# Adaptive layer norm, windowed attention and a mixture of experts on one core: last scatters behind the selects, row numbers made at once, expert weights and final inputs loaded in smaller portions, an opening split over two DMA queues

## The chip, the cores and the metric

The kernel runs on 1 core of a Trainium2 chip. The metric is the device time of one execution in microseconds; the time before is the median of 3 runs. PE is TensorE, DVE VectorE, ACT ScalarE, POOL GpSimd, SP the engine that mostly issues DMAs; SPq and ACTq are their issuing queues.

## What is computed

`x` is 32 batches of 256 tokens of 128 features, in float32. A conditioning vector per batch gives six rows (shift, scale and gate for both halves).

```python
mod = (silu(c) @ wmod).reshape(32, 6, 1, -1)
sa, ca, ga, sb, cb, gb = (mod[:, i] for i in range(6))
ga = (2 * (ga >= 0) - 1) * maximum(abs(ga), 0.25)      # gb the same
h = layernorm(x) * (1 + ca) + sa
x = x + ga * attention(h)
h = layernorm(x) * (1 + cb) + sb
x = x + gb * experts(h)

# attention: 16 heads of 8 features
q, k, v = (h @ W.T + b).reshape(b, 16, 256, 8)
mask = (j >= i - 128) & (j < i + 128)
probs = softmax(where(mask, q @ k.T, 0.0) * 8 ** -0.5)
out = (probs @ v).transpose(0, 2, 1, 3).reshape(b, 256, 128)

# experts: 8 experts, the best 2 per token, hidden size 512
gate = softmax(h @ w_gate.T)
score, idx = top_k(gate, 2)
y_e = gelu(h @ W1[e] + b1[e]) @ W2[e] + b2[e]          # exact gelu
out = sum over the 2 chosen e of score_e * y_e
```

## The kernel before

Attention works through 16 chunks of two batches (`CHUNKS`, index T in the code), each of 8 groups (`CG`) of four heads: 128 groups G in all, four per batch B. A group is one slot of a pipeline that every engine has as an unrolled loop (`over_groups`, 128 + 15 slots); in slot G an engine does parts of several groups. s is the slot within its chunk, j within its batch.

For a group, TensorE makes the scores of four heads (`scores`, L1427 and the mask at L1430) in two PSUM banks pS1a and pS1b; VectorE takes row maxima (`maxima`, L1013) and writes their negative as `nshift` (L1067). TensorE adds it to the queries (pB, L1478 and L1481), ScalarE copies the result (`q_shift`, L1268), TensorE makes shifted scores (L1442), ScalarE their exponentials (`probs`, L1257), POOL clears what lies outside the window with two selects (L763, L765), TensorE weighs the values (pO, L1463), ScalarE copies that (`oT`, L1319) and TensorE turns it back (L1523). Per batch follow the sums of what the mask left out (`head_sums`, L421 to L426, with the mask matmuls L1536), the reciprocal `rden` (L1057), the gated residual (`result`), the second layer norm (`batch_power` on POOL, L688), `row_terms`, the logits, the two best experts, each token's row in its expert's region (`places` to `rows_i`) and its gate (`gates`). POOL then scatters the rows of the batch with indirect DMAs to `x_expert` in HBM (`scatter_rows`, L749), four per batch.

Keys and queries of a chunk take a way through HBM, issued by SP: `flat` is written to `flats`, read back as `compact` (eight DMAs), split by ScalarE into `high` (`round_high`, L1216) and by VectorE into `low` (L868), written as `images`, and read into `k_diag` and `q_pack` (four DMAs each). SP's slot also loads x, values (`v_slot`, L494), residual rows and conditioning rows, and stores `x_mid`. SP runs in order, so a wait of one of these holds all behind it. In the opening it also writes `mod_rows` (L557) and waits until that landed; ScalarE's first exponential waits for the same semaphore `s_mod`. In slots 6 to 13 SP runs `late_load(e)` for the eight experts: a pad write to `x_expert` and the loads of w1, w2 and b2.

After the last group VectorE builds a table of 71 expert steps (21 small operations, L1101 to L1129). Each step takes 256 rows of one expert: SP reads the row number from the table and loads `xs`, TensorE turns it (L1563), makes the hidden layer (L1577), ScalarE the gelu (L1334), TensorE the output (L1595), VectorE adds b2 (`y_sum`, L1173) and copies the weights of a later step into `w_ring` (L1140), ScalarE scales (L1341) and POOL scatters to `y_token` (L806). SP puts the final inputs between the loads of steps 4 to 11:

```python
for half in range(2):
    for u in range(SU):
        tile_load(1 + half, u)
        for t in range(2 * (SU * half + u), 2 * (SU * half + u) + 2):
            sp.dma_start(fin_x[:, t, :, :], x_mid_wide[t]).then_inc(s_fx, 16)
    sp.dma_start(fin_gb[...], gb_half[half, 5]...).then_inc(s_fx, 16)
```

At the end the two results per token are added and the output written.

## Time and profile before

| | us |
|---|---|
| median of 3 runs | 1108.02 (1107.98 to 1108.72) |
| the profiled execution, its own time | 1111.1 |
| its span | 1109.0 |
| PE busy | 987.2 (89%) |
| DVE busy | 720.4 (65%) |
| POOL busy | 695.3 (63%) |
| ACT busy | 681.8 (61%) |

The mean granted TensorE clock is 0.956 of 2.4 GHz. The DMA engines moved 147.45 MB, 133 GB/s on average. Times inside the trace count from the start of the span. A row of a timeline gives the start, how long it took, engine, line, operation and tiles, and in brackets how long the engine was idle before it and what released it.

### The profile page before, as it was taken

Reading aid. Unit: us, or ns where it says so; the run is one execution under the profiler, and the core shown is the slowest. Engines: PE = TensorE matmul, PEld = TensorE weight load, DVE = VectorE, ACT = ScalarE, POOL = GpSimd, SP = SyncE. Lnnn points to the kernel's source line nnn. Section 1 sums busy time; section 2 is a strip of 40 time slices with the busy share of each in tenths; the row PEclk is TensorE's granted clock in tenths of the full one; section 3 lists DMA queues with packets and bytes.
Section 4 is the critical chain, followed back from the end, with each engine's and each line's share of the span. In section 5 each row is a group of like instructions: output and inputs, shape, how many; then the busy total and the mean of one; then the engine's idle time right before and its main releaser. Section 6 shows DMA issues by size and latency. Waiting matters only on the chain.

```text
span 1109.0 us, 26485 instructions
## 1 busy us (share of the span) xinstructions
PE 987.2 (89%) x7913; PEld 776.3 (70%) x7913; DVE 720.4 (65%) x2392; ACT 681.8 (61%) x1709; POOL 695.3 (63%) x972
## 2 busy tenths in 40 slices
PE   5388879999999999999999999972789999999967
PEld 2266667777777777777777777751689999988942
DVE  3365657777787777777778778756455555555525
ACT  3166757777777777777877876762346556555510
POOL 9224467777777877877877878865245555554520
PEclk9588989999999999999999999995899999999989
DMA  3779857567567576576486476111652222222148
GB/s 80 176 155 222 188 134 171 139 155 169 127 175 160 125 184 156 106 198 153 103 197 150 111 189 138 50 41 41 175 138 67 69 72 69 67 69 67 57 158 318
DMA packets 334251, 147.45 MB, mean 133 GB/s; under 512 B 212602, under 2 KB 297924, under 8 KB 334148
## 3 DMA queue, kind: packets, MB, share of 16 engines
q1 hardware_dynamic: 323012, 124.11, 47.8%
q0 software_dynamic: 8640, 17.84, 4.7%
q10 hardware_dynamic: 2496, 4.23, 1.0%
q8 instruction: 52, 0.85, 0.3%
q14 instruction: 51, 0.42, 0.1%
HBM read 80.92 MB, written 65.13 MB: 132 GB/s over the span
## 4 chain that ended last, share of the span: by engine, by line
POOL 37%; issue 31%; DMA 13%; PE 9%; SPq 4%; DVE 3%; ACT 1%; POOLq 1%; DVEq 0%; ACTq 0%
POOL x_expert L749 11%; DMA y_token<-y_out,dest 7%; POOL probs L765 6%; POOL probs L763 3%; POOL y_token L806 3%; PE pO L1595 2%; POOL o_tmp L421 2%; POOL h2f L431 2%; POOL h_rows L436 2%; DMA fin_y<-y_token 2%; POOL h2f L454 2%; POOL x_res L458 2%; POOL h2f L449 2%; DMA flats<-flat 1%; SPq L507 1%
## 5 line engine op out<-in xcount | busy, mean ns | idle before, releaser
L806 POOL DMA_INDIRECT y_token<-y_out,dest x142 | 146.5, 1032 | 142.4 <-DVE row_gate L1157 73.9
L1013 DVE TENSOR_REDUCE row_max<-pS1a 128x2 f32<-128x512 f32 x256 | 174.9, 683 | 64.2 <-PE pS1a L1430 63.1
L1013 DVE TENSOR_REDUCE row_max<-pS1b 128x2 f32<-128x512 f32 x256 | 174.4, 681 | 64.3 <-PE pS1b L1430 62.0
L763 POOL TENSOR_SCALAR_AFFINE_SELECT probs<-probs 128x512 f32<-128x512 f32 x128 | 99.2, 775 | 142.5 <-ACT probs L1257 142.1
L1257 ACT ACTIVATE probs<-pS2b 128x512 f32<-128x512 f32 x256 | 155.3, 607 | 26.0 <-PE pS2b L1442 25.8
L1257 ACT ACTIVATE probs<-pS2a 128x512 f32<-128x512 f32 x256 | 153.5, 600 | 4.5 <-DMA mod_rows<-mod_sb 4.0
L1427 PE MATMUL pS1a<-k_diag,q_pack 128*128 128x256 f32 x512 | 131.7, 339 | 21.3 <-DMA q_pack<-images 17.0
L1595 PEld LDWEIGHTS pO<-w_ring,hidT 128*128 128x128 f32 x1136 | 135.8, 192 | 16.4 <-issue 13.5
L1595 PE MATMUL pO<-w_ring,hidT 128*128 128x128 f32 x1136 | 140.9, 277 | 6.2 <-DVE y_sum L1173 6.2
L749 POOL DMA_INDIRECT x_expert<-h_rows,row_i x120 | 122.7, 1022 | 33.6 <-issue 33.6
L1463 PE MATMUL pO<-probs,v_slot 128*32 128x256 f32 x2048 | 138.9, 389 | 4.9 <-issue 4.9
L1442 PE MATMUL pS2b<-q_shift,k_diag 128*128 128x256 f32 x512 | 125.8, 327 | 6.9 <-ACT oT L1319 4.2
L1427 PEld LDWEIGHTS pS1a<-k_diag,q_pack 128*128 128x128 f32 x512 | 80.0, 194 | 67.4 <-issue 57.3
L1341 ACT ACTIVATE y_out<-y_sum,row_gate 128x128 f32<-128x128 f32 x142 | 49.2, 394 | 122.1 <-DVE y_sum L1173 122.1
L1442 PE MATMUL pS2a<-q_shift,k_diag 128*128 128x256 f32 x512 | 120.6, 317 | 2.8 <-ACT probs L1257 2.8
L1427 PE MATMUL pS1b<-k_diag,q_pack 128*128 128x256 f32 x512 | 114.1, 305 | 1.1 <-DVE row_max L1013 0.5
L1427 PEld LDWEIGHTS pS1b<-k_diag,q_pack 128*128 128x128 f32 x512 | 80.0, 193 | 22.5 <-issue 12.3
L1463 PEld LDWEIGHTS pO<-probs,v_slot 128*32 128x32 f32 x2048 | 54.0, 110 | 54.4 <-issue 19.8
L1268 ACT ACTIVATE q_shift<-pB 128x256 fp32r<-128x256 f32 x128 | 49.4, 386 | 68.9 <-PE pB L1481 68.8
L1442 PEld LDWEIGHTS pS2b<-q_shift,k_diag 128*128 128x128 f32 x512 | 80.1, 197 | 10.5 <-ACT probs L1257 5.6
L1140 DVE COPY w_ring<-experts 128x1156 f32 x71 | 54.4, 766 | 46.0 <-issue 30.6
L1442 PEld LDWEIGHTS pS2a<-q_shift,k_diag 128*128 128x128 f32 x512 | 79.8, 196 | 3.7 <-ACT probs L1257 3.3
(240 smaller groups left out, 2161.3 us busy)
## 6 DMA issues: line engine op xcount, KB each, us to landing
images<-high SPq DMA_DIRECT2D x64, 256.0 KB, 3.4
k_diag<-images SPq DMA_DIRECT2D x64, 192.0 KB
q_pack<-images SPq DMA_DIRECT2D x64, 192.0 KB
xs<-x_expert SPq DMA_DIRECT2D x71, 130.0 KB, 2.2
flats<-flat SPq DMA_DIRECT2D x32, 256.0 KB
compact<-flats SPq DMA_DIRECT2D x128, 64.0 KB, 2.6
images<-low SPq DMA_DIRECT2D x32, 256.0 KB, 2.6
fin_y<-y_token SPq DMA_DIRECT2D x16, 512.0 KB, 5.8
```

What stands on the lines that cost most here:

```text
L749: pool.indirect_dma_start(x_expert[:, :], bass.IndirectOffsetOnAxis(ap=row_i[:, B % RING, k, e:e + 1], axis=0), token_rows(B)[:, e, k, :], ...
L763: pool.affine_select(out=pr[:, :, P:2 * P], in_=pr[:, :, P:2 * P], compare_op=ALU.is_ge, fill=0.0, base=0, pattern=[[0, HG], [-1, P]], cha ...
L765: pool.affine_select(out=pr[:, :, 2 * P:3 * P], in_=pr[:, :, 2 * P:3 * P], compare_op=ALU.is_ge, fill=0.0, base=-1, pattern=[[0, HG], [1, P]],
L806: pool.indirect_dma_start(y_token[:, :], bass.IndirectOffsetOnAxis(ap=dest[:, (u - 1) % SU, k:k + 1], axis=0), y_out[:, (u - 1) % 2, k, :] ...
L1013: dve.tensor_reduce(row_max[:, g % 2, h, :], pS1[h % 2][:, :].rearrange("p (k j) -> p k j", k=NBLK), AX_X, ALU.max).then_inc(s_red, 1)
L1140: dve.tensor_copy(w_ring[:, r, :], experts[:, bass.ds(e, 1), :].rearrange("p o n -> p (o n)")).then_inc(s_w, 1)
L1257: act.activation(probs[:, g % 2, h, :], pS2[h % 2][:, :], ACT.Exp).then_inc(s_exp, 1)
L1268: act.activation(q_shift[:, (g - 1) % 2, :], pB[:, 0:S], ACT.Copy).then_inc(s_qscp, 1)
L1427: pe.matmul(pS1[h % 2][:, k * S:(k + 1) * S], q_pack[:, par, s, k * P:(k + 1) * P], k_diag[:, par, h, s, :], start=(k == 0), stop=False, s ...
L1442: last = pe.matmul(pS2[h % 2][:, k * S:(k + 1) * S], k_diag[:, g2 // CG, h, g2 % CG, k * P:(k + 1) * P], q_shift[:, g % 2, :], start=True, ...
L1463: last = pe.matmul(pO[SLOT * h:SLOT * h + SLOT, 0:S], v_slot[:, g3 // CG, k, g3 % CG, h, :], probs[:, (g - 3) % 2, h, k * S:(k + 1) * S], ...
L1595: last = pe.matmul(pO[:, k * E:(k + 1) * E], hidT[:, q, c, k * P:(k + 1) * P], w, start=(c == 0), stop=(c == HC - 1))
```

## The change

1. *Opening.* The first x chunk is loaded first; cond, wmod, bv and the weights get semaphores of their own; ScalarE issues the loads of the weights and biases. The shift and scale columns of the first half have their own bank, and TensorE's modulation rows (two matmuls to pS1) come behind the first projection. POOL takes `layer_power` between its memsets. Flat and compact of the first chunk's queries go through ScalarE's queue, with the four `mark_ones` between them. The first reads of `k_diag` and `q_pack` are split into the first quarter (two groups, semaphore `s_first`) and the rest.
2. *Expert weights.* The pad writes stay in slots 1 to 11 (`pad_region`); w1, w2 and b2 of expert e go to slot 5 of chunk e + 2.
3. *VectorE's slot.* The reciprocal `rden` comes behind the fourth maximum and nshift; after the last group a batch's row numbers and gates are made in the slot of its places, ahead of `head_sums`.
4. *POOL's last scatters.* None stands between the last selects; those of a batch follow as its rows are made.
5. *Expert steps.* The first row number is read from the table ahead of the wait for the scatters; two `fin_x` loads stay in steps 4 to 11, the other fourteen are issued one per four steps.

```diff
         def _(sp):
-            for n, w in enumerate((wk, wq, wv)):
-                sp.dma_start(w_nat[:, n, :], w).then_inc(s_ld, 16)
-            ...
             load_x_at(0, 0)
+            sp.wait_ge(s_pool0, 1)
+            sp.dma_start(c_in[0:NB, :], cond).then_inc(s_cond, 16)
+            sp.dma_start(wmod_sb[:, :, :], ...).then_inc(s_wmod, 16)
             load_x_at(1, 1)
...
-                if isinstance(it, int) and it == 0 and 6 <= g < 6 + NE:
-                    late_load(g - 6)
+                if G in (1, 2, 3, 6, 7, 9, 10, 11):
+                    pad_region((1, 2, 3, 6, 7, 9, 10, 11).index(G))
...
                 if ahead and s == 5:
                     store_v(T + 2)
+                if s == 5 and 2 <= T < 2 + NE:
+                    late_load(T - 2)
                 if ahead and s == 6:
                     write_flat(T + 2, 0)
...
             sp.wait_ge(s_tab, TAB_STEPS)
-            sp.wait_ge(s_sc, 16 * NB * NBLK * TOPK)
             def tile_load(it, u):
...
                 row = sp.value_load(table[0:1, 0, bass.ds(st, 1)], ...)
+                if isinstance(it, int) and st == 0:
+                    sp.wait_ge(s_sc, 16 * NB * NBLK * TOPK)
...
             for half in range(2):
                 for u in range(SU):
                     tile_load(1 + half, u)
-                    for t in range(2 * (SU * half + u), 2 * (SU * half + u) + 2):
-                        sp.dma_start(fin_x[:, t, :, :], x_mid_wide[t]).then_inc(s_fx, 16)
                 sp.dma_start(fin_gb[...], ...).then_inc(s_fx, 16)
+                sp.dma_start(fin_x[:, CHUNKS - 2 + half, :, :], x_mid_wide[CHUNKS - 2 + half]).then_inc(s_fx, 16)
             with sp.Fori(3, STEPS // SU) as it:
                 for u in range(SU):
                     tile_load(it, u)
+                sp.dma_start(fin_x[:, bass.ds(it - 3, 1), :, :]..., x_mid_wide[bass.ds(it - 3, 1)]...).then_inc(s_fx, 16)
...
 # VectorE
-                if j == 0 and live(B - 4, NB):
+                if G <= GROUPS and j == 0 and live(B - 4, NB):
                     rows_i(B - 4, (B - 4) % RING)
                     gates(B - 4)
...
-                if j == 3 and G >= GROUPS and live(B - 1, NB):
-                    head_sums(dve, B - 1)
...
                 if j == 3 and live(B - 3, NB):
                     rows_f(B - 3)
                     gate_inverse(B - 3)
+                if j == 3 and G > GROUPS and live(B - 3, NB):
+                    rows_i(B - 3, (B - 3) % RING)
+                    gates(B - 3)
+                if j == 3 and G >= GROUPS and live(B - 1, NB):
+                    head_sums(dve, B - 1)
...
 # ScalarE
+            act.dma_start(flats[1]..., flat[:, 1, :, :]).then_inc(s_fw[1], 16)
+            act.wait_ge(s_one, 1)
+            mark_ones(act, 0)
+            act.wait_ge(s_fw[1], 16)
+            for a in range(QUADS):
+                rows = slice(HG * D * a, HG * D * a + HG * D)
+                act.dma_start(compact[rows, 1, :, :, :]..., flats[1][...]).then_inc(s_cin[1], 16)
             normalise(1, 1, range(NT))
```

SP in the opening, from the first chunk's flats to its last reads of keys and queries. Before:

```order
L500 DMA flats<-flat 128x4x128 [waits s_flatk]
L500 DMA flats<-flat 128x4x128 [waits s_flatq]
L483 DMA v_rows<-v_tok 128x4x128 [waits s_v]
L507 DMA compact<-flats 32x16x32 [waits s_fwk]
L507 DMA compact<-flats 32x16x32 x3
L507 DMA compact<-flats 32x16x32 [waits s_fwq]
L507 DMA compact<-flats 32x16x32 x3
...
L528 DMA k_diag<-images 24x4x512 [waits s_diag0,s_imgk]
L528 DMA k_diag<-images 24x4x512 x3
L535 DMA q_pack<-images 24x4x512 [waits s_imgq,s_pool0]
L535 DMA q_pack<-images 24x4x512 x3
```

and after:

```order
L499 DMA flats<-flat 128x4x128 [waits s_flatk]
L506 DMA compact<-flats 32x16x32 [waits s_fwk]
L506 DMA compact<-flats 32x16x32 x3
L482 DMA v_rows<-v_tok 128x4x128 [waits s_v]
...
L546 DMA k_diag<-images 24x512 [waits s_diag0,s_imgk]
L546 DMA k_diag<-images 24x512 x3
L551 DMA q_pack<-images 24x512 [waits s_pool0,s_imgq]
L551 DMA q_pack<-images 24x512 x3
L554 DMA k_diag<-images 24x3x512 x4
L557 DMA q_pack<-images 24x3x512 x4
```

The query's flat and compact have left SP's queue, and eight small reads stand ahead of the eight large ones.

VectorE in the first slot of a chunk (here a chunk that comes after the opening; `mean_off` belongs to the next x, `rden` is the reciprocal that waits for `s_f2`, POOL's `o_rows`). Before:

```order
L1041 TENSOR_SCALAR e_arg<-nshift 128x4x2x4 [waits s_f1,s_nm]
L1013 TENSOR_REDUCE row_max<-pS1a 128x2 [waits s_s1]
L1057 RECIPROCAL rden<-o_rows 128x32 [waits s_f2]
L1013 TENSOR_REDUCE row_max<-pS1b 128x2 [waits s_s1]
L1067 SCALAR_TENSOR_TENSOR nshift<-row_max,nfloor 128x4x2 [waits s_earg,s_qs,s_red]
L852 SCALAR_TENSOR_TENSOR mean_off<-mean_var,rstd 128x4 [waits s_rstd]
```

and after:

```order
L1061 TENSOR_SCALAR e_arg<-nshift 128x4x2x4 [waits s_f1,s_nm]
L1035 TENSOR_REDUCE row_max<-pS1a 128x2 [waits s_s1]
L1035 TENSOR_REDUCE row_max<-pS1b 128x2 [waits s_s1]
L1086 SCALAR_TENSOR_TENSOR nshift<-row_max,nfloor 128x4x2 [waits s_earg,s_qs,s_red]
L1091 RECIPROCAL rden<-o_rows 128x32 [waits s_f2]
L865 SCALAR_TENSOR_TENSOR mean_off<-mean_var,rstd 128x4 [waits s_rstd]
```

The reciprocal moved behind the fourth maximum and nshift.

POOL behind the last group (AFFINE_SELECT are the selects of `probs`, L688 and L706 the first operation of `batch_power`). Before:

```order
L763 AFFINE_SELECT probs<-probs 128x4x128 [waits s_exp]
L765 AFFINE_SELECT probs<-probs 128x4x128
L749 DMA x_expert<-h_rows,row_i 65536x130 [waits s_dup,s_id,s_gate,s_row]
L749 DMA x_expert<-h_rows,row_i 65536x130
L763 AFFINE_SELECT probs<-probs 128x4x128 [waits s_exp]
L765 AFFINE_SELECT probs<-probs 128x4x128
L688 TENSOR_SCALAR var_eps<-mean_var 128x2 [waits s_n2,s_aggr2]
L690 TENSOR_TENSOR rstd<-var_eps,minus_half 128x2 [waits s_rstd2]
L749 DMA x_expert<-h_rows,row_i 65536x130 [waits s_dup,s_id,s_gate,s_row]
L749 DMA x_expert<-h_rows,row_i 65536x130
```

and after:

```order
L783 AFFINE_SELECT probs<-probs 128x4x128 [waits s_exp]
L785 AFFINE_SELECT probs<-probs 128x4x128
L783 AFFINE_SELECT probs<-probs 128x4x128 [waits s_exp]
L785 AFFINE_SELECT probs<-probs 128x4x128
L706 TENSOR_SCALAR var_eps<-mean_var 128x2 [waits s_n2,s_aggr2]
L708 TENSOR_TENSOR rstd<-var_eps,minus_half 128x2 [waits s_rstd2]
L769 DMA x_expert<-h_rows,row_i 65536x130 [waits s_dup,s_id,s_gate,s_row]
L769 DMA x_expert<-h_rows,row_i 65536x130
L769 DMA x_expert<-h_rows,row_i 65536x130 [waits s_dup,s_id,s_gate,s_row]
L769 DMA x_expert<-h_rows,row_i 65536x130
L769 DMA x_expert<-h_rows,row_i 65536x130 [waits s_dup,s_id,s_gate,s_row]
L769 DMA x_expert<-h_rows,row_i 65536x130
```

The scatters of batch 28 moved behind the last two selects and the next power, and one of batch 29 follows them there.

## Rows read from the trace of the kernel before

**Rows 1.** Timeline of VectorE, nshift of groups 2, 8, 24, 32: start, us, engine.

```profile
63.33 0.17 DVE L1067 SCALAR_TENSOR_TENSOR nshift<-row_max,nfloor 128x8 fp32r<-128x8 f32 x1
...
93.93 0.17 DVE L1067 SCALAR_TENSOR_TENSOR nshift<-row_max,nfloor 128x8 fp32r<-128x8 f32 x1
...
192.83 0.56 DVE L1067 SCALAR_TENSOR_TENSOR nshift<-row_max,nfloor 128x8 fp32r<-128x8 f32 x1
...
235.44 0.56 DVE L1067 SCALAR_TENSOR_TENSOR nshift<-row_max,nfloor 128x8 fp32r<-128x8 f32 x1
```

**Rows 2.** Chain of waits, 0 to 110 us: start, us, what the chain ran through.

```profile
3.70 4.30 DMA wmod_sb<-in_L_wmod_dram
...
37.98 8.54 DMA flats<-flat
...
55.93 5.04 DMA mod_rows<-mod_sb
```

**Rows 3.** Timeline of TensorE, 50 to 115 us.

```profile
99.54 0.79 PE L1442 MATMUL pS2b<-q_shift,k_diag 128*128 128x256 f32 x2 [4.18 <-ACT oT L1319]
```

**Rows 4.** Timeline of all engines, 0 to 75 us.

```profile
8.84 2.52 ACTq L410 DMA_DIRECT2D k_diag<-ones_k  x4
...
22.78 1.64 ACT L1222 ACTIVATE xn<-x_in,mean_off,rstd 128x128 f32<-128x128 f32 x4
...
24.20 5.37 SPq L507 DMA_DIRECT2D compact<-flats  x8
...
27.40 0.69 ACT L1210 ACTIVATE flat<-pPa,bias_dc 128x512 f32<-128x512 f32 x1 [1.22 <-PE pPa L1390]
...
31.57 1.07 ACT L1216 CAST high<-compact 128x512 fp32r<-128x512 f32 x1 [1.46 <-DMA compact<-flats]
...
46.14 0.77 PE L1427 MATMUL pS1a<-k_diag,q_pack 128*128 128x256 f32 x2 [17.03 <-DMA q_pack<-images]
```

**Rows 5.** Timeline of all engines, 403 to 411 us, the first slot of a chunk.

```profile
404.30 1.09 ACT L1216 CAST high<-compact 128x512 fp32r<-128x512 f32 x1 [0.22 <-DMA compact<-flats]
...
405.27 0.35 DVE L1057 RECIPROCAL rden<-o_rows 128x32 f32<-128x32 f32 x1 [1.35 <-POOL o_rows L426]
...
406.81 0.39 PE L1478 MATMUL pB<-q_pack,ident_r 128*128 128x256 f32 x1 [1.11 <-DVE nshift L1067]
...
407.86 0.38 PE L1494 MATMUL pO<-ident,h_rows 128*128 128x128 f32 x2
```

**Rows 6.** Windows 260 to 265 us (busy, clock, DMA share, GB/s), and DMA's GB/s, 28 to 48 us.

```profile
260.00:265.00 5.00, 5.00 (x45) 3.73 (x44) 3.19 (x15) 2.94 (x8) 2.19 (x3) 1.00 0.94 203
...
GB/s 107 113 70 139 80 106 366 377 389 385 78 381 356 389 324 176 242 229 164 160 188 173 246 254 234 222 236 199 162 156 205 156 172 135 215 258 258 259 121 34
```

**Rows 7.** Timelines of ScalarE and TensorE in the first slot of another chunk.

```profile
320.71 1.08 ACT L1216 CAST high<-compact 128x512 fp32r<-128x512 f32 x1 [2.19 <-DMA compact<-flats]
...
322.60 0.44 PE L1494 MATMUL pO<-ident,h_rows 128*128 128x128 f32 x2
```

**Rows 8.** Timeline of all engines, 735 to 812 us.

```profile
741.64 1.07 PE L1463 MATMUL pO<-probs,v_slot 128*32 128x256 f32 x16
...
746.65 0.97 POOL L749 DMA_INDIRECT x_expert<-h_rows,row_i  x1 [4.00 <-issue]
...
748.96 1.93 PE L1463 MATMUL pO<-probs,v_slot 128*32 128x256 f32 x16 [4.87 <-issue]
...
776.92 0.19 DVE L1129 CAST table<-step_expert 1x71 int32<-1x71 f32 x1
...
778.77 5.07 SPq L639 DMA_DIRECT2D xs<-x_expert  x5
```

**Rows 9.** Timeline of TensorE, 783 to 840 us.

```profile
788.27 1.95 PE L1595 MATMUL pO<-w_ring,hidT 128*128 128x128 f32 x16
...
805.43 2.45 PE L1595 MATMUL pO<-w_ring,hidT 128*128 128x128 f32 x16 [2.06 <-DVE y_sum L1173]
...
831.60 2.02 PE L1595 MATMUL pO<-w_ring,hidT 128*128 128x128 f32 x16 [0.39 <-DVE y_sum L1173]
```

149 lines of the change are left out of this document (89 added, 60 removed).

## The prediction, made before the changed kernel ran

> **What bounds the kernel now.** I read the chain of waits first, then where the groups of attention stand in time, then what TensorE waited for, then the turn from attention to experts. The kernel has 128 groups; each ends on VectorE with one write of nshift, so these writes are a clock of the pipeline. From group 24 to group 32 they stand 42.61 us apart, and that chunk length repeats [rows 1]: TensorE works through it with one gap. Before that the spacing is not steady. From group 2 (63.33) to group 24 (192.83) it is 129.5 us [rows 1]. So the kernel has four places where time is lost: the opening until group 2, the 22 groups after it, one gap per chunk, and the turn to the experts with the first expert steps.
>
> In the opening the chain runs through SP's queue, not through an engine: the wait for wmod (landed at 8.00), the second chunk's flats (8.54 us to land) and mod_rows (issued 55.93, 5.04 us) [rows 2]. Later TensorE stands 4.18 us at 99.54 for oT [rows 3], behind a ScalarE that waits for a late compact read.
>
> **Opening.** *Columns.* cond is no longer issued behind the weights, and Exp no longer waits for wmod. ScalarE now issues five loads and loads its table, so I put Exp at 4.2 instead of 8.02: 3.8 earlier. TensorE's modulation-row matmuls (2.7 us) and two VectorE copies leave the way to the first projection. Together the q flat, out of ScalarE where the next chunk's normalising starts at 22.78 [rows 4], comes some 5.8 us earlier, at 17.0. *What takes it back.* ScalarE now issues the q flat (0.4), the four ones (2.52 [rows 4]) and four of the eight compact reads (half of 5.37 [rows 4]): 5.6 us. Only then does it do what ran from 22.78 to 28.09 (5.3 us [rows 4]), and only then the rounding of both images. This gives 17.0 + 5.6 + 5.3 = 27.9 for k and 29.0 for q, against 31.57 for q [rows 4]: 2.6 of the 5.8 us survive, and 2.3 at the landed image.
>
> *First quarter.* The first two groups need a quarter of the 1.57 MB of keys and queries, so scores can start near 38 instead of 46.14 [rows 4]. I cost this at nothing: the exponentials of group 2 need mod_rows, which lands at 60.97 [rows 2]. SP still has the same bytes of keys and queries, two flats, eight compact reads and v_slot ahead of it. TensorE's early start becomes a longer wait at group 2. SP gains 2.3 less the issue of eight more transfers: **-1.5 us** (0 to -3) at group 2.
>
> Here a rule of the Trainium skill weighs against the change. The trace shows the eight compact reads costing 5.37 us of issue [rows 4], half of which now runs on ScalarE. The Trainium skill (DMA: Bandwidth & Descriptors, "Issuing engines are not separate DMA queues") says that a second issuing engine saves only sequencer time, since all transfers share the same sixteen DMA engines. By it the opening could bring 0 instead of 1.5 if the transfers are the limit.
>
> **Groups 2 to 24.** Before: 129.5 us. After: groups 2 to 8 as before (30.6 [rows 1]). The loads of expert weights leave this stretch; only eight pad writes of 0.13 MB stay. With the stall of [rows 3] and its like at group 17 gone, groups 8 to 16 take a steady chunk less the gap below, 42.6 - 1.1 = 41.5. Groups 16 to 24 take 43.1, since the first moved weight load falls there. Sum 115.2. I add 2.5 for stalls that the pads and v_slot's 32-byte pieces leave: 117.7, so **-11.8 us** (-6 to -15).
>
> **The gap of each chunk.** At every eighth group VectorE waited 1.35 us for POOL's o_rows before its last maximum, nshift came late, and TensorE stood 1.11 us [rows 5]. The change puts the reciprocal behind nshift. What is late next: ScalarE's oT, ready 1.84 us after its rounding starts at 404.30, so at 406.14, and POOL's h_rows at 406.73; TensorE would want them at 407.86 - 1.11 = 406.75 [rows 5]. Both just make it, so the whole 1.11 is gained where nothing else moves. Such gaps stand at groups 88, 96 and 104 (the last two chunks have none): **-3.3 us** (0 to -3.3).
>
> **The weight loads in the steady chunks.** For chunks 2 to 9 SP now issues w1, w2 and b2 (0.26 + 0.26 + 0.07 = 0.59 MB) ahead of x_res and the next flats. This is in a stretch where the DMA engines are 94% busy at 203 GB/s [rows 6]. So the k flat, its compact read and ScalarE's rounding come later by the load's own time: 0.59 MB at 203 GB/s is 2.9 us, at the 389 GB/s that the image writes reached in the opening [rows 6] 1.5. I take 2.2, between them, since most of its pieces are no smaller than those around it. How much slack is there? In one chunk the rounding came 1.98 us late against the pattern (it waited 2.19 [rows 7] against 0.22), and TensorE's transpose followed 1.89 after it at 322.60 [rows 7]. In the usual chunk 407.86 - 404.30 = 3.56 lie between the two [rows 5], so 3.56 - 1.89 = 1.67 are slack. Cost per chunk: 2.2 - 1.67 = 0.5, and the gap's 1.11 is not gained there. Group 24 is counted above, so seven chunks: **+3.5 us** (0 to +9).
>
> **The turn.** POOL's second scatter of batch 28 started 4.00 us after the first ended, with nothing that the profile names; the selects of the last group queued behind it, and TensorE stood 4.87 us [rows 8]. Now that scatter stands behind the selects: exponentials end at 742.6, selects at 743.9, the pO matmuls start at 743.95 instead of 748.96, 5.0 earlier. They took 1.93 at the lowered clock against 1.07 before the wait [rows 8]; with the mask matmuls I take 1.2 more. Putting batch 29's rows ahead of head_sums, where VectorE waits anyway, saves 0.65. POOL's six scatters of batches 28 and 29 (1.27 us each) then end near 752.8, when it is wanted at 752.6 for batch 31's power. Batch 31's scatters follow its rows and land near 769.5. VectorE's table ends at 776.92 + 0.19 [rows 8] less 6.85, 770.3. The scatter landing at 777.7 no longer comes last, the first address is read ahead of its wait, and the first xs load goes out near 771.4 instead of 778.77 [rows 8]: **-7.4 us** (-3 to -8).
>
> Here the pause itself is the unknown. VectorE stood idle until 743.86 in it. The Trainium skill (DMA: Bandwidth & Descriptors, "SWDGE vs HWDGE vs iDMA") names a lock by VectorE that can hold GpSimd's descriptor writing; the trace does not support it here, and by it the pause would not come again.
>
> **Expert steps.** From 788.27 to 831.60 ten steps took 43.3 us where ten of 3.78 take 37.8 [rows 9]. 2.06 of it is one wait at 805.43 [rows 9] for VectorE, held by a scatter that landed 6.48 us after its issue among two fin_x loads per step and fin_gb. With one fin_x per four steps I expect 5.0 of the 5.5 back, and pay for fourteen loads in the steady steps, about 0.15 each: **-3.0 us** (-5 to +1). The final sums are as before.
>
> **Sum.** -1.5 - 11.8 - 3.3 + 3.5 - 7.4 - 3.0 = -23.5. The profiled span is 1109.0 and its execution 1111.1; the median of the runs is 1108.02, so I take 23.5 from that: **1084.5 us**.
>
> **Rivals.** (a) *The pause follows the scatter.* If the 4.00 us belong to that transfer and not to its place, POOL has them between batch 28's scatters, and batch 31's power comes 4.2 late: 1088.7. For it: no other scatter of rows paused so. Against: its place is all that differs. (b) *The early stalls stay.* If v_slot, the ones and the pads fill the DMA engines in chunks 0 and 1 even without weights, half of 11.8 stays: 1090.4. For it: SP still waits for mod_rows first. Against: the weight loads are 4.7 MB of that stretch. (c) *Slower: the weight loads block the steady chunks.* If the 512-byte pieces and the broadcast b2 move at half the rate of the stretch, some 100 GB/s, a load takes 5.9 us, of which 4.2 pass the slack. Eight of them cost 34 in place of 4.0 (the seven above and group 24's), 30 more: 1114.5. It decides against the change from 3.4 us of TensorE time per load (the 27.5 us of gains without any load cost, over eight). For it: the stretch is full. Against: such pieces moved no slower in the opening.
>
> **How the numbers follow.** Forecast 0.47; (a) 0.25; (b) 0.20; (c) 0.05; 0.03 for a smaller loss that ends within 2.2 us (0.2%, about what a measurement of this kernel can tell) of the time before. The forecast's own bounds are 1077 to 1092; with (a) and (b), which reach 1097 together, the range is 1077 to 1097. Faster 0.92, same 0.03, slower 0.05.
>
> **What would show it.** Scores start near 38 and then wait about 10 us at group 2; nshift of group 2 at 61.8, of group 24 near 179.5; the nshift gap gone; ScalarE's rounding waiting some 2 us in chunks 2 to 9 and those chunks 43.1 long; no TensorE wait near the last group; first xs load 7 us nearer to the last group; no wait of 2 us in the first expert steps. Wrong would be: chunks of 45 us or more, a 4 us pause of POOL elsewhere, or a stall of 5 us at groups 9 or 17.

## The result and the profile after

The changed kernel takes 1113.28 us (median of 20 runs) where the kernel before takes 1108.03 (20 runs): a ratio of 1.0056 with a 95% interval of 1.0039 to 1.0073, so 5 to 6 us slower. I had forecast 1084.5. A later set of 12 runs gave 1.0060 (1.0032 to 1.0088). The executions of the changed kernel spread from 1107.4 to 1121.7. Its profiled one was the slowest (1121.65), so I read a second trace too (`after_again`, profiled at 1115.3, its median). Where a line is shown, it is of the first trace unless the text says otherwise.

From the page of the changed kernel:

```profile
span 1119.9 us, 26524 instructions
...
PE 997.6 (89%) x7913; PEld 782.0 (70%) x7913; DVE 730.2 (65%) x2392; ACT 681.8 (61%) x1709; POOL 699.1 (62%) x972
```

The nshift writes that answer to [rows 1], groups 2, 24, 88 and 127:

```profile
68.94 0.17 DVE L1086 SCALAR_TENSOR_TENSOR nshift<-row_max,nfloor 128x8 fp32r<-128x8 f32 x1
...
184.44 0.72 DVE L1086 SCALAR_TENSOR_TENSOR nshift<-row_max,nfloor 128x8 fp32r<-128x8 f32 x1
...
546.11 0.73 DVE L1086 SCALAR_TENSOR_TENSOR nshift<-row_max,nfloor 128x8 fp32r<-128x8 f32 x1
...
747.83 0.17 DVE L1086 SCALAR_TENSOR_TENSOR nshift<-row_max,nfloor 128x8 fp32r<-128x8 f32 x1
```

They cut the span into stretches that can be set beside the terms of the prediction:

| stretch | before | after | after_again | change forecast | measured (second trace) |
|---|---|---|---|---|---|
| start to group 2 | 63.3 | 68.9 | 69.9 | -1.5 | +6.6 |
| groups 2 to 24 | 129.5 | 115.5 | 115.6 | -11.8 | -13.9 |
| groups 24 to 127 | 541.3 | 563.4 | 557.8 | +0.2 | +16.5 |
| group 127 to the first xs load | 44.7 | 39.2 | 39.6 | -7.4 | -5.1 |
| first xs load to the end | 330.2 | 332.9 | 330.4 | -3.0 | +0.2 |
| span | 1109.0 | 1119.9 | 1113.3 | -23.5 | +4.3 |

Two terms have the right sign and about the right size: groups 2 to 24 and the turn to the experts. Three are wrong: the opening by 8 us, the steady chunks by 16 (22 in the first trace), the expert steps by 3 (6 in the first).

Single traces differ by themselves. Eight of them, the two here and six below, share the changed kernel's opening; in these group 2 stands between 68.90 and 70.28 us, group 16 between 140.70 and 144.71, group 24 between 182.67 and 186.70. e10 shares it with the kernel before and took 126.4 us for groups 2 to 24, not 129.5. So a difference of 2 or 3 us there, read from one trace on each side, shows little.

**The steady chunks.** The view of TensorE's waits (waiting operation, what ended the wait, us in total, times, longest) has for the kernel before:

```profile
PE pB L1478 <- DVE nshift L1067: 14.4, 17, 1.1
```

and for the changed kernel:

```profile
PE pO L1534 <- ACT oT L1355: 23.1, 10, 4.1
...
PE pB L1518 <- DVE nshift L1086: 2.5, 7, 0.5
```

The 1.11 us for nshift of [rows 5] are gone; what is left of such waits is 0.5 us and less. In their place TensorE waits for ScalarE's oT, ten times and up to 4.1 us. Timeline of ScalarE and TensorE in the first slot of the chunk of group 24:

```profile
187.45 1.06 ACT L1245 CAST high<-compact 128x512 fp32r<-128x512 f32 x1 [3.49 <-DMA compact<-flats]
...
189.32 0.69 PE L1534 MATMUL pO<-ident,h_rows 128*128 128x128 f32 x2 [2.78 <-ACT oT L1355]
```

ScalarE's rounding waits 3.49 us for the compact read of the next chunk's keys, oT stands behind it in ScalarE's order, and TensorE waits 2.78. And SP's queue ahead of that:

```profile
170.23 0.51 SPq L578 DMA_DIRECT2D experts<-in_L_ffn_W_dram  x1
170.78 0.45 SPq L579 DMA_DIRECT2D experts<-in_L_ffn_W_dram  x1
171.27 1.14 SPq L581 DMA_DIRECT2D experts<-in_L_ffn_b_dram  x1
172.51 0.38 SPq L631 DMA_DIRECT2D x_res<-in_L_attn_x_dram  x1
172.93 2.52 SPq L633 DMA_DIRECT2D ga_all<-mod_rows  x1
175.55 1.54 SPq L499 DMA_DIRECT2D flats<-flat  x1
...
182.40 6.15 SPq L506 DMA_DIRECT2D compact<-flats  x8
```

The three weight loads go first, then the issue of ga_all grows long (2.52 us), and the k flat goes out behind all of them, 8.89 us ahead of group 24's nshift (184.44). With the loads moved away (e1 below) it goes out 13.15 us ahead of that nshift (184.12):

```profile
170.97 0.39 SPq L499 DMA_DIRECT2D flats<-flat  x1
...
179.01 6.40 SPq L506 DMA_DIRECT2D compact<-flats  x8
```

The stall has a second part. Windows of two microseconds around it (columns as in [rows 6]; the number behind POOL's is the granted clock):

```profile
186.00:188.00 2.00, 0.54 (x5) 0.30 (x3) 1.13 (x2) 0.55 (x1) 0.99 (x3) 1.00 0.63 98
188.00:190.00 2.00, 0.68 (x3) 0.68 (x4) 0.00 (x0) 2.00 (x5) 0.92 (x2) 0.62 0.58 93
190.00:192.00 2.00, 2.00 (x12) 1.91 (x10) 0.44 (x1) 1.15 (x5) 1.84 (x4) 0.50 0.84 242
192.00:194.00 2.00, 2.00 (x17) 1.22 (x20) 1.57 (x4) 1.72 (x5) 0.76 (x2) 0.50 0.67 222
194.00:196.00 2.00, 2.00 (x20) 1.15 (x13) 1.19 (x4) 0.44 (x2) 1.82 (x3) 0.67 0.39 142
```

From 188 us, within the wait of 2.78, to 195 the granted clock is the lower of its two levels, 1.2 GHz instead of 2.4, so TensorE worked the first six microseconds behind the wait at half speed. In this trace the lower clock followed seven of the eight waits, 1.72 us being the shortest of them, and not the one of 1.46 us:

```profile
370.00:372.00 2.00, 0.54 (x5) 0.30 (x4) 0.99 (x2) 2.00 (x5) 1.23 (x4) 1.00 0.53 83
372.00:374.00 2.00, 1.88 (x15) 1.60 (x15) 0.85 (x2) 1.79 (x7) 1.92 (x4) 1.00 0.88 236
```

The chunk with the wait of 2.78 took 46.54 us, the one with 1.46 took 42.85, and one without a wait takes 42.03: 4.5 us lost by the first, 0.8 by the second.

The length of a wait does not decide alone. In the second trace only five of the eight were followed by the lower clock, those of 2.21 and 2.58 us were not; in e3 below one of 2.68 was not, and this is the stretch behind it:

```profile
318.00:320.00 2.00, 1.88 (x15) 1.60 (x15) 0.75 (x2) 1.79 (x6) 1.92 (x4) 1.00 0.85 235
320.00:322.00 2.00, 2.00 (x23) 1.24 (x24) 1.97 (x3) 1.91 (x6) 1.73 (x3) 1.00 0.75 277
```

In e1 a wait of 1.68 us (at 398.79) was. What the clock costs can be read apart from the wait. In the traces of the changed kernel and of the kernels below, 31 chunks have a wait between 1.2 and 2.7 us and the full clock behind it; each lost its wait less 0.6 us, against 42.03. The 22 with one short stretch of the lower clock lost some 1.1 us more, the eight with a longer stretch, as at 188 to 195 us, 1.6 to 2.4 more.

**The opening.** Timeline of all engines, 5 to 14 us:

```profile
6.67 3.54 POOL L712 MEMSET k_diag<- 128x2048 f32 x2
6.82 5.21 DVE L974 COPY bias_row<-bias_nat 2x128 f32<-2x128 f32 x1
...
7.02 5.01 DVE L865 SCALAR_TENSOR_TENSOR mean_off<-mean_var,rstd 128x4 f32<-128x4 f32 x1
10.16 1.79 POOL L719 MEMSET q_pack<- 128x2048 f32 x1
...
12.09 1.65 ACT L1251 ACTIVATE xn<-x_in,mean_off,rstd 128x128 f32<-128x128 f32 x4 [7.44 <-DVE mean_off L865]
```

A copy of 2x128 numbers takes 5.21 us. It begins behind the start of POOL's memset and ends 0.08 us behind the end of the last one; mean_off behind it, and with it ScalarE's first normalising, wait along. The kernel before shows the same in small. There the copy met only the last 0.4 us of a memset, and it too ended 0.08 us behind it (10.65 and 10.57):

```profile
8.69 1.88 POOL L698 MEMSET q_pack<- 128x2048 f32 x1
...
10.18 0.47 DVE L833 COPY bias_row<-bias_nat 2x128 f32<-2x128 f32 x1
```

### The profile page after: what moved, and what is told of

The parts are those of the page before. It is cut to its first block, busy times and chain, and to the rows that moved or that the text cites. A ratio compares the mean times of both kernels' runs of the same rounds, so it can differ in the third digit from the quotient of the medians.

```text
span 1119.9 us, 26524 instructions
## 1 busy us (share of the span) xinstructions
PE 997.6 (89%) x7913; PEld 782.0 (70%) x7913; DVE 730.2 (65%) x2392; ACT 681.8 (61%) x1709; POOL 699.1 (62%) x972
## 4 chain that ended last, share of the span: by engine, by line
POOL 37%; issue 32%; DMA 13%; PE 7%; SPq 4%; DVE 3%; ACT 1%; POOLq 1%; ACTq 1%; DVEq 1%
POOL x_expert L769 11%; DMA y_token<-y_out,dest 7%; POOL probs L785 6%; POOL probs L783 4%; POOL y_token L827 3%; POOL o_tmp L425 2%; DMA flats<-flat 2%; POOL h2f L458 2%; POOL h2f L435 2%; POOL h_rows L440 2%; PE pO L1635 2%; DMA fin_y<-y_token 2%; POOL x_res L462 2%; POOL h2f L453 1%; SPq L493 1%
## 5 line engine op out<-in xcount | busy, mean ns | idle before, releaser
L827 POOL DMA_INDIRECT y_token<-y_out,dest x142 | 148.9, 1049 | 142.5 <-DVE row_gate L1182 68.9
L1482 PE MATMUL pS2b<-q_shift,k_diag 128*128 128x256 f32 x512 | 128.4, 333 | 3.9 <-ACT oT L1355 1.9
L1467 PE MATMUL pS1b<-k_diag,q_pack 128*128 128x256 f32 x512 | 115.5, 308 | 1.5 <-DVE row_max L1035 1.1
L1482 PEld LDWEIGHTS pS2b<-q_shift,k_diag 128*128 128x128 f32 x512 | 82.5, 202 | 6.5 <-ACT probs L1293 3.8
```

The lines of the kernel that those rows point to most:

```text
L827: pool.indirect_dma_start(y_token[:, :], bass.IndirectOffsetOnAxis(ap=dest[:, (u - 1) % SU, k:k + 1], axis=0), y_out[:, (u - 1) % 2, k, :] ...
L1467: pe.matmul(pS1[h % 2][:, k * S:(k + 1) * S], q_pack[:, par, s, k * P:(k + 1) * P], k_diag[:, par, h, s, :], start=(k == 0), stop=False, s ...
L1482: last = pe.matmul(pS2[h % 2][:, k * S:(k + 1) * S], k_diag[:, g2 // CG, h, g2 % CG, k * P:(k + 1) * P], q_shift[:, g % 2, :], start=True, ...
```

## The experiments

The diffs of e1 to e8, e9, e11 and e12 are against the changed kernel or the one named, those of e4 and e10 against the kernel before. Ratios are to the kernel before, run on the same chip, with 95% intervals. "Rounding wait", "TensorE wait" and "chunk" are means over the eight chunks that have a weight load in the changed kernel (groups 24 to 80): the wait of ScalarE's L1245 for compact, the wait of TensorE's transposes for oT in the same slot, and the time from the nshift of the chunk's first group to that of the next chunk's.

| kernel | ratio | rounding wait | TensorE wait | chunk |
|---|---|---|---|---|
| before | 1 | 0.84 | 0 (1.11 for nshift) | 42.65 |
| changed, two traces | 1.0056, 1.0060 | 3.27, 3.12 | 2.57, 2.42 | 45.21, 44.67 |
| e1_loads_idle | 0.9875 | 1.15 | 0.62 | 42.41 |
| e2_loads_early | 0.9992 | 1.16 | 0.65 | 42.37 |
| e9_w1_slot5 | 0.9916 | 1.40 | 0.83 | 42.56 |
| e11_w2_slot5 | 0.9929 | 2.12 | 1.44 | 43.25 |
| e12_b2_slot5 | 0.9902 | 1.11 | 0.55 | 42.19 |
| e4_rden_only | 0.9966 | 1.25 | 0.74 | 42.36 |

**1. The loads elsewhere in the chunk.**

```diff
-                if s == 5 and 2 <= T < 2 + NE:
-                    late_load(T - 2)
...
                     sp.dma_start(cs_all[:, :, :], ...).then_inc(s_cs, 16)
+                if s == 2 and 2 <= T < 2 + NE:
+                    late_load(T - 2)
```

> The changed kernel with one move: the three weight loads of an expert are issued behind x_mid and the shift and scale rows in slot 2 of a chunk, where the trace shows SP idle for 6 us and the DMA engines at 0 to 2 GB/s, instead of slot 5, where they stand between the reads of the next chunk's images and the next flats. Theory A (it is the place: the loads delay the k flat, its compact read and ScalarE's rounding): the wait of 2.1 to 4.8 us of ScalarE's rounding and the 1.5 to 4.1 us stall of TensorE go, chunks 3 to 10 take about 42.1 us instead of 42.9 to 47.2, the median falls by 15 to 25 us to 1089 to 1098. Rival B (it is the bytes: 0.59 MB per chunk are too much wherever they stand): chunks stay above 44 us and the median within 4 us of 1113.

Measured: 1093.31 us, ratio 0.9875 (0.9860 to 0.9889), 20 us less than the changed kernel, with the same bytes. The waits of TensorE for oT have become

```profile
PE pO L1534 <- ACT oT L1355: 5.9, 6, 1.7
```

Theory A holds, B falls: it is the place. In slot 2 nothing follows on SP for 6 us and the DMA engines are nearly idle, and the loads cost nothing that can be measured in the chunk (42.41 us, 42.37 with none, e2). Which of the two it is, the order on SP or the full DMA engines, this run does not separate; 9 to 11 bear on it.

**2. The loads back in the opening.**

```diff
+                if isinstance(it, int) and it == 0 and 6 <= g < 6 + NE:
+                    late_load(g - 6)
...
-                if s == 5 and 2 <= T < 2 + NE:
-                    late_load(T - 2)
```

> The changed kernel with the weight loads of all experts back in slots 6 to 13 of the opening (pads as in the changed kernel). Theory A: chunks 3 to 10 take 42.1 us; groups 2 to 24 take again some 129 us where the changed kernel took 115.5; both together about 11 us less than the changed kernel, 1102 us. Rival B2 (the 14 us gained between group 2 and 24 came from VectorE's order, the pads and the opening, not from the weights): groups 2 to 24 stay near 116 us and the time is 1090 us.

Measured: 0.9992 (0.9979 to 1.0005), 1105.69 us. Steady chunks as in e1. Groups 2 to 24 took 123.9 us: 8.3 more than in the changed kernel and 5.6 less than before. So the weights were 8 of the 14 us won there, not all as theory A had it and not none as B2. In the opening the loads cost 8 us in this stretch, 12 by the medians of e2 and e1, in slot 5 some 20, in slot 2 next to none.

**3. The copy that waits for POOL.**

```diff
-            free_step(dve.tensor_copy(bias_row[...], bias_nat[...]))
+            free_step(dve.tensor_tensor(bias_row[...], bias_nat[...], bias_nat[...], ALU.max))
```

> The changed kernel with VectorE's copy of bias_row (2x128 elements, 5.21 us in the trace, ending when POOL's memset of q_pack ends) written as a maximum of the two equal inputs. Theory C (the copy can't run beside POOL's memset, the two-input form can): it takes under 0.6 us, the first normalising on ScalarE starts near 7.5 instead of 12.09, the nshift of group 2 comes about 4.5 us earlier, the median falls by 4 to 5 us. Rival D (any VectorE operation is held there, or the opening is bound by SP's queue): the next VectorE operation shows the 5 us, or group 2 gains under 1.5 us.

Measured: 1106.95 us, ratio 1.0005 (0.9988 to 1.0021). The operation, beside the same memset:

```profile
6.78 3.54 POOL L712 MEMSET k_diag<- 128x2048 f32 x2
6.86 0.38 DVE L974 TENSOR_TENSOR bias_row<-bias_nat 2x128 f32<-2x128 f32 x1
...
7.17 0.14 DVE L865 SCALAR_TENSOR_TENSOR mean_off<-mean_var,rstd 128x4 f32<-128x4 f32 x1
7.35 1.65 ACT L1252 ACTIVATE xn<-x_in,mean_off,rstd 128x128 f32<-128x128 f32 x4 [2.56 <-DVE mean_off L865]
```

5.21 us have become 0.38, the nshift of group 2 stands at 65.07 instead of 68.94 and 69.93, that of group 24 at 179.32 instead of 184.44 and 185.52. Theory C holds: 5 us at group 24 and in the ratio (1.0056 to 1.0005), for one instruction. The Trainium skill (SBUF — State Buffer, "Who interferes with whom") says that a VectorE copy can enter a mode that takes the ports it shares with GpSimd, that whoever comes second is then held for the whole instruction, and that tensor_tensor has no such mode and contends only with GpSimd's reads; by that page the memset, which reads nothing, lets the maximum pass, and both traces agree. The copy, though, was held through three memsets one behind the other, and not through the first alone.

**4. Only the reciprocal moved.**

```diff
-                if j == 0 and live(B - 2, NB):
-                    dve.wait_ge(s_f2, B - 1)
-                    dve.reciprocal(rden...).then_inc(s_den, 1)
                 if live(G, GROUPS):
                     maxima(3)
                     ...
                     dve.scalar_tensor_tensor(out=nshift...).then_inc(s_nm, 1)
+                if j == 0 and live(B - 2, NB):
+                    dve.wait_ge(s_f2, B - 1)
+                    dve.reciprocal(rden...).then_inc(s_den, 1)
```

> The kernel before with one edit: the reciprocal of a chunk's first slot stands behind the fourth maximum and nshift. My prediction had all of TensorE's 1.11 us gap gained at each chunk: 13 chunks, 14 us less, 1094 us. The trace of the changed kernel says 0.55 us per chunk without a weight load: 7 us less, 1101 us. Rival E (what is late next takes all back): within 1 us of the kernel before.

Measured: 0.9966 (0.9954 to 0.9979), 3.7 us less, where I had forecast up to 14 and the trace of the changed kernel 7. A chunk without a late rounding takes 42.03 instead of 42.60, so 0.57 of the 1.11 are gained. In chunks where the rounding waits 2.3 us, TensorE's wait for nshift has turned into one of 1.6 us for oT, and they take 43.0. Groups 24 to 127 together took 540.1 us instead of 541.3, so of the 3.7 us little is shown to come from the gaps.

**5. The first queries' transfers back on SP.** On top of e3:

```diff
             write_flat(0, 0)
+            write_flat(0, 1)
+            store_v(0)
             read_compact(0, 0)
-            store_v(0)
+            read_compact(0, 1)
...
-            act.dma_start(flats[1]..., flat[:, 1, :, :]).then_inc(s_fw[1], 16)
...
-                act.dma_start(compact[rows, 1, :, :, :]..., flats[1][...]).then_inc(s_cin[1], 16)
```

> The changed kernel with the copy of bias_row as a two-input maximum (as in e3_bias_tt) and, new, the first chunk's query flat and its four compact reads issued by SP as before the change; ScalarE keeps the four ones only. Theory G (what ScalarE issues delays its normalising of the second chunk and, behind it, both roundings): the normalising starts near 19.9 instead of 22.98, the first rounding near 26.5 instead of 29.60, the first nshift near 40.6 instead of 43.74, and the median is 3 us below e3_bias_tt's. Rival H (SP's eight compact reads take the three microseconds instead, or mod_rows gates group 2 all the same): group 2 stays within 1 us of 65.07 and the time within 1 us of e3_bias_tt's.

Measured: first nshift 40.32 instead of 43.74, group 2 at 61.25 instead of 65.07: theory G's 3 us are there. At group 24 the two stand 1.1 us apart (178.25 against 179.32), less than such traces differ by themselves; TensorE's wait for oT at group 9 has grown from 1.87 to 3.62. The ratio is 0.9964 (0.9937 to 0.9992), too wide to tell 3 us from 1.

**6. mod_rows written early.** On top of e3:

```diff
+            sp.wait_ge(s_dve0, DVE_ROWS)
+            sp.dma_start(mod_rows, mod_sb[:, :, :]).then_inc(s_mod, 16)
             write_image(0, 0)
...
             load_v(0, 0)
-            sp.wait_ge(s_dve0, DVE_ROWS)
-            sp.dma_start(mod_rows, mod_sb[:, :, :]).then_inc(s_mod, 16)
             sp.wait_ge(s_mod, 16)
```

> The changed kernel with the copy of bias_row as in e3_bias_tt and, new, the write of mod_rows ahead of the first chunk's images on SP, where SP stands idle for 9 us, instead of behind the second chunk's flats, compact reads and v_slot. Theory I (ScalarE's first exponential, 6.2 us late for TensorE, waits only for mod_rows): that stall goes, the nshift of group 2 comes at about 58.5 instead of 65.07 and the median falls by 5 to 6 us against e3_bias_tt. Rival J (the second chunk's keys and v_slot are as late as mod_rows was): the gain at group 2 is lost again by group 9, in a longer wait for oT.

Measured: group 2 at 58.31, 6.8 us earlier, as theory I had it. Then TensorE stands

```profile
87.98 0.77 PE L1468 MATMUL pS1a<-k_diag,q_pack 128*128 128x256 f32 x2 [3.82 <-issue]
97.59 0.50 PE L1483 MATMUL pS2b<-q_shift,k_diag 128*128 128x256 f32 x2 [2.27 <-ACT oT L1356]
```

and the nshift of group 16 is at 137.50 against 137.29 without the edit. Ratio 1.0001 (0.9979 to 1.0023). J holds: the gain at group 2 is lost again, and the ratio is e3's. That groups 8 to 16 wait for the second chunk's way through HBM is argued from the wait for oT and not shown; the profile names nothing for the 3.82 us. So of the 6.6 us by which group 2 is late, the 5 of the copy counted, since it delays both chunks; mod_rows does not while the rest is as here (see 15).

**7. fin_x as before.** On top of e1:

```diff
                 for u in range(SU):
                     tile_load(1 + half, u)
+                    for t in range(2 * (SU * half + u), 2 * (SU * half + u) + 2):
+                        sp.dma_start(fin_x[:, t, :, :], x_mid_wide[t]).then_inc(s_fx, 16)
...
-                sp.dma_start(fin_x[:, CHUNKS - 2 + half, :, :], ...).then_inc(s_fx, 16)
...
-                sp.dma_start(fin_x[:, bass.ds(it - 3, 1), :, :]..., ...).then_inc(s_fx, 16)
```

> The kernel of e1_loads_idle with the sixteen fin_x loads back in expert steps 4 to 11, two per step. My prediction (steps 4 to 11 gain 5.0 us by the change, the others lose 2.1): this kernel is 3 us slower than e1_loads_idle. Theory K (what the traces show: steps 4 to 12 gained 2.3 us and steps 12 to 56 lost 2.3): steps 4 to 12 take 35.6 us instead of 32.9, steps 12 to 56 167.8 instead of 170.0, and the time is that of e1_loads_idle within 1 us.

Measured: 0.9889 (0.9863 to 0.9916) against e1's 0.9875: no difference. VectorE's `w_ring` copies are a clock of the steps. They are counted from 0 here, the first two, made back to back, as one. Numbers 4, 12 and 56 in e1_loads_idle:

```profile
781.28 0.76 DVE L1165 COPY w_ring<-experts 128x1156 f32 x1 [0.64 <-issue]
...
814.15 0.77 DVE L1165 COPY w_ring<-experts 128x1156 f32 x1 [0.71 <-issue]
...
984.18 0.80 DVE L1165 COPY w_ring<-experts 128x1156 f32 x1 [0.70 <-issue]
```

and in e7_finx_before:

```profile
780.99 0.79 DVE L1164 COPY w_ring<-experts 128x1156 f32 x1 [0.65 <-issue]
...
815.73 0.77 DVE L1164 COPY w_ring<-experts 128x1156 f32 x1 [0.70 <-issue]
...
983.95 0.76 DVE L1164 COPY w_ring<-experts 128x1156 f32 x1 [0.71 <-issue]
```

Eight steps take 32.87 us with the spread loads and 34.74 with the old ones, the next 44 take 170.03 and 168.22. K holds: spreading moves 1.8 us from one place to the other.

**8. POOL's pause.** On top of e1, batch 20's first scatter of rows issued a second time, one slot later (two waits for its semaphore go with it).

```diff
+                if B == 20 and k == 1:
+                    pool.wait_ge(s_sc, 16 * (TOPK * NBLK * B + TOPK))
+                    pool.indirect_dma_start(x_expert[...], ...row_i[:, B % RING, 0, 0:1]..., token_rows(B)[:, 0, 0, :], None).then_inc(s_extra, 16)
```

> The kernel of e1_loads_idle with one scatter more on POOL, batch 20's first one repeated a slot later. In every trace POOL pauses 3.1 to 4.0 us between the 113th and the 114th scatter of rows, batch 28's first and second. Theory L (the pause belongs to the number of DMAs that POOL has issued): it comes ahead of batch 28's first scatter now, where POOL waits anyway, and the first xs load comes about 3 us earlier after the last group. Theory M (it belongs to the place in the program, or to batch 28's data): it stays between batch 28's first and second scatter, and the time is that of e1_loads_idle.

In the changed kernel the pause of [rows 8] came again, between the same two scatters of batch 28, though they now stand behind the selects:

```profile
758.77 1.11 POOL L769 DMA_INDIRECT x_expert<-h_rows,row_i  x1 [0.20 <-issue]
763.21 1.07 POOL L769 DMA_INDIRECT x_expert<-h_rows,row_i  x1 [3.33 <-issue]
```

With one scatter more it stands ahead of batch 28's first, and the second follows at once:

```profile
737.73 1.09 POOL L777 DMA_INDIRECT x_expert<-h_rows,row_i  x1 [2.13 <-issue]
739.13 0.98 POOL L777 DMA_INDIRECT x_expert<-h_rows,row_i  x1 [0.30 <-issue]
```

So it belongs to the 114th scatter, as theory L says, and neither to the place nor to batch 28. But waiting does not serve it in full ahead of time: it still cost 1.9 us when the scatter came due, the first xs load moved by 0.8 us (38.0 us behind group 127 instead of 38.7), and the ratio is 0.9879 (0.9850 to 0.9907), that of e1. What it is was not found.

**9 to 11. One part of the load at a time.** The other two parts stand in slot 2; for w1:

```diff
+            def load_w1(e):
+                sp.dma_start(experts[:, e, 0:HID], w1[e]).then_inc(s_ldx, 16)
             def late_load(e):
-                sp.dma_start(experts[:, e, 0:HID], w1[e]).then_inc(s_ldx, 16)
...
+                if s == 2 and 2 <= T < 2 + NE:
+                    late_load(T - 2)
...
                 if s == 5 and 2 <= T < 2 + NE:
-                    late_load(T - 2)
+                    load_w1(T - 2)
```

> The changed kernel with w2 and b2 of each expert in slot 2 and w1 alone (0.26 of the 0.59 MB) left in slot 5. Over groups 24 to 80 ScalarE's rounding waited 3.3 us (changed kernel) and 2.8 us (e3_bias_tt), without a load in slot 5 1.1 to 1.3 us, so a whole load delays it by some 1.9 us. Theory N (the delay goes by the bytes, and TensorE has only about 1.2 us of slack behind the rounding): the wait is about 2.0 us, the chunks 42.8 us on average, the ratio to the kernel before 0.993 (6 us above e1_loads_idle). Rival O (any DMA ahead of the k flat costs its whole latency): wait 3 us, chunks above 44 us, ratio 1.00. Rival P (the issue time of three DMAs on SP is what counts): wait 1.4 us, chunks 42.1 us, ratio 0.988.

> The changed kernel with only w2 (0.26 MB in 512 pieces of 512 bytes) left in slot 5, w1 and b2 in slot 2. With w1 alone (0.26 MB in rows of 2 KB) there the rounding waited 1.4 us and the chunks took 42.6, against 3.3 and 45.2 with all three and 1.15 and 42.4 with none. Theory Q (the number of pieces sets the delay): w2 has 512 of the 768 pieces: wait about 2.5 us, chunks 43.7, ratio 0.998. Theory R (the parts cost alike by their bytes, and only their sum passes the slack): as w1, wait 1.4, chunks 42.6, ratio 0.991.

> The changed kernel with only b2 (one row of 512 bytes read 128 times, 0.07 MB) left in slot 5, w1 and w2 in slot 2. Theory Q and R: 0.2 to 0.4 us of wait more than with none (1.15), chunks 42.4, ratio 0.988. Theory S (128 reads of one row of HBM are slow): wait above 2 us, chunks above 43 us, ratio above 0.994.

Measured: see the table. Left alone in slot 5, w1 (128 rows of 2 KB) adds 0.25 us to the rounding's wait, b2 nothing, w2 (512 pieces of 512 bytes, as many bytes as w1) 1.0, and all three 2.0. Q is nearest: the pieces count for more than the bytes. Neither R nor S holds, and b2 stayed below what Q and R gave it. For w1, theory N's wait of 2.0 us came as 1.40, the number that rival P had, and O's 3 us did not come; P alone falls with w2, which is also one issue on SP and costs four times as much. The kernels with no load in slot 5 differ by up to 0.4 us in this wait (0.85 to 1.25), so w1's 0.25 is near what such traces can tell, w2's 1.0 is not. The parts add up to 1.2 to 1.3 of the 2.0, and the ratios (0.9916, 0.9929, 0.9902) do not separate them within their intervals; whether SP's longer queue makes the rest was not tried.

**12. Only the end of attention.** The kernel before with part 4 of the change, the first edit of part 5 and the second half of part 3:

```diff
-                if G == GROUPS:
-                    scatter_rows(B - 4, 0)
...
+                if G > GROUPS and j == 3 and live(B - 4, NB - 3):
+                    for k in range(NBLK):
+                        scatter_rows(B - 4, k)
+                    scatter_rows(B - 3, 0)
...
+                if j == 3 and G > GROUPS and live(B - 3, NB):
+                    rows_i(B - 3, (B - 3) % RING)
+                    gates(B - 3)
...
-            sp.wait_ge(s_sc, 16 * NB * NBLK * TOPK)
...
+                if isinstance(it, int) and st == 0:
+                    sp.wait_ge(s_sc, 16 * NB * NBLK * TOPK)
```

> The kernel before with the change's edits behind the last group alone: the order of POOL's last scatters, VectorE's row numbers and gates ahead of head_sums, the first row number read ahead of the wait for the scatters. My prediction: 7.4 us less if no pause comes, 3.2 with the pause behind the selects. The traces with the whole change: the first xs load 5.5 to 5.9 us nearer to the last group though the pause is there. So 5.7 us less than the kernel before, a ratio of 0.995; if the lower clock or the first expert steps take it back, 0.998 to 1.00.

Measured: 0.9944 (0.9927 to 0.9962), 6.2 us less, with the first xs load 39.1 us behind group 127 (44.7 before, 39.2 and 39.6 in the changed kernel). This part does alone what it does in the whole.

**13. The changed kernel again**, with no edit.

> The changed kernel unchanged, beside the next two on the same chip. Its profiled execution was one of its slowest (1121.65 where the median is 1113.28). A second trace should show chunks 3 to 10 at 44 to 45.5 us, a rounding wait of 2.5 to 3.5 us, a ratio of 1.004 to 1.007. If the chunks are near 43 us and the ratio is the same, the loads are not what makes the median slower.

Measured: 1115.36 us, 1.0060 (1.0032 to 1.0088), rounding wait 3.12, chunks 44.67. As expected.

**14 and 15. What helped, together.** The edits of e1, e3 and e5 in one kernel, and with e6's as well.

> The changed kernel with the three edits that helped alone put together: the weight loads in slot 2 (e1_loads_idle), the copy of bias_row as a two-input maximum (e3_bias_tt), the first chunk's query flat and compact reads on SP (e5_q_on_sp). If they add up: 0.9875 for the first, 0.005 less for the second, 0.001 to 0.004 less for the third, a ratio of 0.979 to 0.982 to the kernel before. If the stall at group 9 takes the opening's gain back once the loads no longer stall the chunks behind it, 0.985.

> b1_loads_bias_q with mod_rows written ahead of the first images as in e6_mod_rows_early. There the 6.8 us won at group 2 were lost by group 16. Theory: lost here too, within 1 us of b1_loads_bias_q. Rival: with the query flat off ScalarE the second chunk's keys come early enough, and 2 to 3 us stay.

Measured: 0.9809 (0.9784 to 0.9835) for the first, 0.9798 (0.9773 to 0.9824) for the second, 1091.15 and 1089.33 us where the kernel before took 1111.67 on that chip. They add up, within the intervals. mod_rows early makes no difference that the times can tell. In the traces group 24 stands 3.3 us earlier with it (175.51 against 178.84), which is what the rival had, but two traces can differ by that much alone; whether mod_rows counts once the query's transfers are off ScalarE stays open. So with three edits the change is about 2% faster than the kernel before, near what I had forecast for it as it stood (1084.5 to 1108.02 is 0.979). That is luck in the number: the forecast knew none of the three edits, and the profiled execution of b1 is shorter by 16.4 us, not by 23.5, with its expert steps 3.6 us longer than before.

## Why the prediction was wrong

**The weight loads in the steady chunks** is the step that failed: +3.5 for the loads and -3.3 for the gaps, 0.2 in sum, where 16.5 us were lost. Of its three numbers one was right. I priced a load at 2.2 us of delay for the rounding; 3.12 against 1.15 is 2.0. The slack was wrong. I took the 1.67 us of [rows 5], the chunk at 404.30, and called it usual, but its rounding waited 0.22, the least of any of the eight that waited at all; the mean was 0.84 and [rows 7] had shown one at 2.19. With the reciprocal moved TensorE comes 1.11 earlier to the same point, and its wait is the rounding's less 0.70 (3.49 to 2.78, 2.14 to 1.46), which agrees with what the rows of before allow: 1.67 + 0.22 - 1.11 = 0.78. Load and mean wait together give a stall of 2.42 in the place of 1.11, so 1.3 us more per chunk instead of 0.5. The third number was missing: most of the waits were followed by 1.2 GHz (five of eight and seven of eight), which adds 0.8 to 1.2 us per chunk and makes the loss 2.0 (second trace) to 2.6 (first) on 42.65. I knew the gap's gain and the load's cost to lie in the same slot of the same chunks, and still read the slack from one chunk. The first load also fell into the chunk of group 24, not into groups 16 to 24, where I had put its cost.

**Rival (c)** named this stretch and the sign, and gave 3.4 us per load as the price from which it would decide. Its condition did not come: it wanted a load to delay the rounding by 5.9 us, and the delay was 2.0, about what the forecast had. The loads cost 20 us in all, 2.5 each (e1 against the changed kernel), by the smaller slack and the lower clock. That was enough, because the gains without them were 14 us, not 27.5. A threshold that is a quotient of my own gains moves with them; a chance of 0.05 for it was too low for a stretch whose DMA share I had just read as 0.94.

**The opening** failed too: -1.5 forecast, +6.6 at group 2. I costed at nothing that POOL's memsets and VectorE's small operations now run at the same time, and had the q flat out of ScalarE at 17.0. It came at 21.57. About 5 us of it are the copy (e3); the transfers on ScalarE make 3.8 at group 2 (e5), since I took back 5.6 us for them but left the second chunk's projection, 6.6 us from 27.52 to the first rounding at 34.15, at 5.3. Without both, group 2 stands at 61.25, where I had put it (61.8) with the transfers on ScalarE. I had cited the Trainium skill (DMA: Bandwidth & Descriptors, "Issuing engines are not separate DMA queues") for 0 instead of -1.5; e5 and e3 side by side show a loss at group 2, since the second engine's issue time lay on the path. Scores started at 44.04, not near 38. "mod_rows still gates" was right (a wait of 5.6 us), and its worth was not asked: e6 shows it at nothing by group 16.

**Groups 2 to 24** (-11.8, measured -13.9) was right in size. Of the cause, the weights were 8.3 (e2); what the other 5 are was not tried. Rival (b) fell with it: the stall of [rows 3] came down to 1.86 us, and none followed at group 17.

**The gap of each chunk** (1.11 all gained "where nothing else moves") was too large even there: 0.57. I had POOL's h_rows just in time (406.73 against 406.75). It is late by 0.24 us in such a chunk of e1, and the nshift of a later group by 0.27:

```profile
483.68 0.41 PE L1534 MATMUL pO<-ident,h_rows 128*128 128x128 f32 x2 [0.24 <-POOL h_rows L440]
```

Of the -3.3 us that I gave to groups 88, 96 and 104, nothing came: groups 88 to 127 took 200.1 us before, 200.4 in the second trace and 200.2 in e1. The late roundings that I read as a property of the loads are in the kernel before as well.

**The turn** (-7.4, measured -5.1 to -5.5 and 6.2 as a part alone): rival (a) came true, the pause followed the scatter, and my price for that, 4.2 us, was too high; the forecast was missed by 2 us. The rest of the step, selects ahead of the scatters and no stall near the last group, came as described.

**Expert steps** (-3.0, measured between +0.2 and +2.7): steps 4 to 12 gained 1.9 to 2.8 us, not 5.0, and the eleven loads in the next 44 steps cost 1.8 to 2.8, so about 0.2 each where I said 0.15. Both sizes were off, and their difference was the whole term. From the first xs load to the end, traces of one and the same code took between 328.8 and 333.9 us, so the sign of the whole is not shown either way; e7 shows only that the placing of the fin_x loads makes no difference that can be told.

Two of the signs that I had named for being wrong came: chunks of 45 us (45.21 on average in the first trace) and POOL's pause in another place (3.3 us).

## What to carry to other kernels

Slack is read from the worst of the repetitions and from their mean, not from the one that the timeline happens to show, and it has to be read again after every other edit that lets the waiting engine arrive earlier. A transfer that must be moved goes where the queue and the DMA engines are idle, and what counts is what stands behind it in the queue: the same 4.7 MB cost 20 us, some 8 to 12 or next to nothing by their place. Where an edit lets two engines run side by side that did not before, look at each short operation of the one under the long ones of the other.
